# A new order of all steps of a fused four-layer graph network on eight cores

## The chip, the cores and the metric

The kernel runs on the 8 cores of one Trainium2 chip. Each core has its own engines: PE (TensorE, matmuls), DVE (VectorE), ACT (ScalarE), POOL (GpSimd) and SP (SyncE, which here issues loads). The metric is device time of the slowest core, in microseconds.

## The reference, cut to what matters

`x` is 32 samples of 256 x 512 in fp32, `adj` is 256 x 256. Four layers follow each other, each on the normalised rectified input and each added to it:

```python
h = relu(layernorm(x));  x = x + L0(h)   # attention over the 512 nodes, weights adj
h = relu(layernorm(x));  x = x + L1(h)   # gram matrices of h@W_lang and h@W_grav, mixed, masked by adj
h = relu(layernorm(x));  x = x + L2(h)   # adj.T * adj.T support matrix on h, plus bias
h = relu(layernorm(x));  x = x + L3(h)   # as L1, with its own W_lang, W_grav, W_V, W_O

# L0: q = wq.h, k = wk.h; att = softmax(leaky_relu(q_j + k_i)); out = relu(adj @ (h @ att.T) + bm)
# L1, L3: z_l = h@W_lang.T, z_g = h@W_grav.T, v = h@W_V.T
#   A_l = relu(cosine(z_l, z_l)) without the diagonal, A_g = exp(-|z_g - z_g'|^2 / 2 sigma^2) without the diagonal
#   K = w*rownorm(A_l*adj) + (1-w)*rownorm(A_g*adj);  out = (K @ v) @ W_O.T
```

## The kernel before, in words

The 32 samples are cut over the cores, four to a core, and every core has all matrices. A core takes its samples in two pairs. Of each pair one goes through the buffers of slot a and one through those of slot b; in the step names `a` and `b` are the first pair, `A` and `B` the second, the digit is the layer. To keep fp32 accuracy in fp16 matmuls, every operand is split into a high part (written on ACT) and a low part (written on DVE), and a product is three fp16 matmuls.

Steps named `W` prepare the matrices. `W1`, `W2`, `W3` are lang, grav and the product W_V x W_O ("vo") of layer 1; `W4`, `W5`, `W6` are vo, lang and grav of layer 3. `M` loads halves of a matrix, `PF` and `PR` are fp32 products on PE that make vo, `CO` copies them out, `MX` takes maxima of a part on DVE, `MF` the maximum over all parts, `MR` turns it into a row on PE, `SC` makes a power of two of it, `HI` and `LO` write the high and the low part.

The matrices of layer 3 are "late": there is no room to keep them in fp32. vo3 is stored to DRAM (`W4VO0`, `W4VO1`), and then all three are read in tiles of 128 x 512 through two buffers, once for the maxima (`LX`) and, when the scale is known, once more for the split (`LS`). A tile load waits until the tile two before it has been used. Their scale does not go over PE: `W3MF` is followed by `W3BC` on the load queue (L522 and L525), which stores the 128 x 3 maxima (1.5 KB) and loads them back into all partitions; `W3SC` on DVE waits for that load (L1301) and reads it (L1306).

The order of the work is written out by hand for each engine in `ORDER` (L42): one list for the loads that SP issues and one each for PE, ACT, DVE and POOL. Each engine runs its list from first to last (`run`, L461), and each step waits for semaphores of the steps that it needs; a step that waits holds all that stand behind it on its engine. Waits that depend on the order (how many maxima or splits are done) are counted from the lists.

Of the sample steps, those named below are: `BS`, `ST` row statistics (DVE) and the power of the variance (POOL, L1381); `H`, `N` the rectified and the plain normalised input (ACT; `H` on DVE is its low part); `QA` q and k, `AH` adj times h, `QK` rows of q and k, `UV`, `EV`, `EH`, `E` the exponentials, `AT` the attention, `RS`, `OM`, `OT` its scale and turn, `X` the sum of layer 0; `T` the turned input; `G`, `L` the projections on grav and lang; `GG`, `GL` the gram matrices; `DG`, `DL` their diagonals; `TG`, `TL` the turned halves; `CG`, `CL`, `EG` copies and the Gaussian; `RL`, `RW`, `BG`, `KL`, `K` the kernel matrix; `V` the values; `KT` its turn; `Y` the result of layers 1 and 3; `S` and `AB` the matmul and the bias of layer 2.

Of the kernel before, what the change touches and what calls it, by code (L numbers as in the profile page):

```python
# [40 lines left out]

ORDER = {  # L42
    "load": """
        W0M0 W0A W1M0 a0X b0X W0M1 W1M1 W2M0 W2M1 W3M0 W3M1 W4M0 W4M1 W5M0 W5M1 W5LX0 W5LX1 W5LX2 W5LX3 W6LX0
# [8 lines left out]
        a3V3 b3GG b3GL a3Y0 a3Y1 b3TG b3V0 A0AT0 b3TL b3RL A0AT1 A0AT2 A0AT3 b3V1 A0OT b3KT b3V2 b3V3 b3Y0
        b3Y1 A1T B0AT0 B0AT1 B0AT2 B0AT3 A1G0 B0OT A1G1 A1L0 A1L1 A1GG A1GL B1T A1TG A1V0 A1TL A1RL B1G0 B1G1
        A1V1 A1KT A1V2 A1V3 B1L0 A1Y0 A1Y1 B1L1 B1GG B1GL B1TG B1V0 B1TL B1RL A2S B1V1 B1KT B1V2 B1V3 B1Y0 A3T
        B1Y1 A3G0 A3G1 A3L0 B2S A3L1 A3GG A3GL B3T A3TG A3V0 A3TL B3G0 A3RL B3G1 B3L0 B3L1 B3GG B3GL A3V1 B3TG
        B3V0 B3TL B3RL B3V1 A3KT A3V2 A3V3 B3KT B3V2 B3V3 A3Y0 A3Y1 B3Y0 B3Y1""",
    "act": """
        W0C W0AD a0H0 a0N0 a0H1 a0N1 a0QK W0EX a0AH0 a0AH1 W3CO0 W3CO1 a0UV W1HI0 W1HI1 W3CO2 W3CO3 a0EV0
        a0EV1 W2HI0 a0EH0 a0EV2 a0EH1 a0EV3 a0EH2 b0H0 a0EH3 b0N0 W2HI1 W3HI0 W3HI1 W4CO0 b0H1 b0N1 a0OM0  # L60
        W4CO1 a0OM1 a0AT0 a0AT1 W4CO2 W0SH W4CO3 b0QK a1N0 b0AH0 a1N1 b0AH1 a1T0 a1T1 b0UV b0EV0 b0EV1 b0EH0
        b0EV2 b0EH1 b0EV3 b0EH2 b0EH3 a1G0 b0OM0 b0OM1 a1G1 b0AT0 b0AT1 A0H0 a1L0 A0N0 A0H1 A0N1 a1L1 b1N0
        b1N1 b1T0 b1T1 a1CG a1CL a1EG a1KL a1V0 B0H0 B0N0 B0H1 a1KT b1G0 a1V1 b1G1 b1L0 a2H0 a2N0 b1L1 W5HI0
        b1CG b1CL W5HI1 a2H1 a2N1 A0QK b1EG W5HI2 b1KL A0AH0 W5HI3 A0AH1 b1V0 b1KT b1V1 W6HI0 B0N1 W6HI1 A0UV
        B0QK W6HI2 a3N0 a3N1 W6HI3 a3T0 a3T1 B0AH0 b2H0 b2N0 b2H1 W4HI0 B0AH1 A0EV0 a3G0 A0EV1 b2N1 W4HI1 a3G1
        a3L0 b3N0 b3N1 a3L1 B0UV b3T0 b3T1 W4HI2 W4HI3 a3CG A0EH0 A0EV2 A0EH1 a3CL b3G0 A0EV3 b3G1 A0EH2 a3EG
        b3L0 a3KL A0EH3 a3V0 B0EV0 b3L1 a3KT a3V1 b3CG b3CL B0EV1 B0EH0 B0EV2 B0EH1 a3ST b3EG b3KL A0OM0 A0OM1
        b3V0 A0AT0 A0AT1 B0EV3 b3KT b3V1 A1N0 A1N1 A1T0 A1T1 B0EH2 B0EH3 B0OM0 B0OM1 b3ST B0AT0 B0AT1 A1G0
        A1G1 A1L0 B1N0 B1N1 A1L1 A1CG A1CL B1T0 B1T1 B1G0 A1EG A1KL B1G1 A1V0 A1KT A1V1 B1L0 B1L1 A2H0 A2N0
# [11 lines left out]
        b1V0 A0AH1 b1KT b1V1 W6LO0 A0Q W6LO1 B0H1 a3ST b1Y0 b1Y1 b2BS0 b2BS1 b2ST W6LO2 W6LO3 a3T0 a3T1 W4LO0
        B0QM B0AH0 b2H0 b2H1 B0AH1 b2S0 b2S1 A0E0 b3BS0 b3BS1 b3ST a3G0 B0Q a3G1 W4LO1 a3L0 a3L1 W3FA a3DG
        b3T0 b3T1 A0E1 W4LO2 W4LO3 a3DL A0E2 a3RW a3RL a3BG A0E3 a3K a3V0 b3G0 b3G1 b3L0 b3L1 B0E0 a3KT a3V1
        b3DG b3DL a3Y0 a3Y1 B0E1 b3RW A0E4 b3RL b3BG A0RS A0OM0 A0OM1 b3K b3V0 A0X0 A0X1 A1BS0 A1BS1 b3KT b3V1
# [1385 lines left out]
```

How the kernel before makes its waits and increments, by code:

```python
    def link(self, eng, ins, slot, sample):  # L118
        self.n[slot] += 1
        ins.then_inc(self[slot], 1)
        eng.wait_ge(self[slot], self.at(sample, self.n[slot]))
# [350 lines left out]
            def load(s, j, layer, n):  # L472
                if later(j):
                    sp.wait_ge(x1_done[s], x1_done.at(j, 0))
                sp.dma_start(xin[s][:], x_dram[2 * j + s]).then_inc(xin_landed[s], 16)
# [11 lines left out]
            def load_bias(s, j, layer, n):  # L488
                sp.wait_ge(c_landed, 16)
                sp.dma_start(bias_row[:], bias2.partition_broadcast(P)).then_inc(c_landed, 16)
# [7 lines left out]
                def step(s, j, k, part):  # L499
                    name = MATS[k + 1]
                    n = LATE_LOADS.index(of_matrix(kind, name, part))
                    if n > 1:
                        last = LATE_LOADS[n - 2]
                        m, p = MATS[int(last[1]) + 1], int(last[-1])
                        if last[2:4] == "LX" and kind == "LS":
                            sp.wait_ge(scaled, LATE_SET + 1)
                        elif last[2:4] == "LX":
                            sp.wait_ge(*max_of(of_matrix("MX", m, p)))
                        else:
                            sp.wait_ge(*low_of(m, p))
                    if name == "vo3":
                        sp.wait_ge(vo3_stored, 16 * 2)
                    sp.dma_start(late_tile[n % 2][:], late_matrices[name][part * P:(part + 1) * P, :]).then_inc(
                        late_landed[n % 2], 16)
```

## Time and profile before

| | us |
|---|---|
| median of 3 runs | 316.38 |
| lowest, highest | 315.51, 329.82 |
| the profiled execution | 317.4 |
| its span, slowest core (core 0) | 315.6 |
| spans of the eight cores | 311.6 to 315.6 |
| PE, DVE, ACT, POOL busy | 286.6, 228.7, 162.6, 40.9 |
| PE share of the span | 91% |

The span runs from the first to the last instruction of a core, the time of an execution is longer by what lies around it, here 1.8 us. Busy times of engines overlap. "PEclk" is the TensorE clock that was granted, as a share of 2.4 GHz. In rows of instructions a bracket at the end says how long the engine was idle before and what released it.

### The profile page before, as it was taken

To read this page: it belongs to the slowest core of one execution; us is meant where nothing else is said; L and a number is where in the kernel's file an instruction comes from. 1 tells how busy PE (TensorE), PEld (TensorE's weight loads), DVE (VectorE), ACT (ScalarE), POOL (GpSimd) and SP (SyncE) were. 2 spreads that over 40 slices of the span, in tenths; PEclk is the share of its full clock that TensorE was granted. 3 is DMA by queue.
4 is the path that set the end of the run, shared out by engine and by line. 5 is a ranking of instruction groups with operands and counts; after the bars stand their busy time and mean duration, and the time that the engine had idled before them with its cause. 6 is when DMAs were issued, how large, how long until landed. Compare 5 with 4: busy or idle time off the path is not lost.

```text
span 315.6 us, 5406 instructions; the slowest of 8 cores (311.6 to 315.6 us)
## 1 busy us (share of the span) xinstructions
PE 286.6 (91%) x2079; PEld 206.4 (65%) x2079; DVE 228.7 (72%) x624; ACT 162.6 (52%) x288; POOL 40.9 (13%) x61
## 2 busy tenths in 40 slices
...
GB/s 145 302 331 252 4 33 135 167 35 126 74 35 9 84 98 36 34 101 69 33 3 2 0 69 1 0 69 0 2 0 2 2 0 2 0 3 0 2 0 133
DMA packets 10377, 18.89 MB, mean 60 GB/s; under 512 B 1136, under 2 KB 1520, under 8 KB 10352
## 3 DMA queue, kind: packets, MB, share of 16 engines
...
## 4 chain that ended last, share of the span: by engine, by line
PE 59%; DVE 15%; issue 8%; DMA 7%; ACT 6%; POOL 3%; SPq 1%; DVEq 0%; ACTq 0%; POOLq 0%
PE bank_b L663 11%; PE bank_a L663 7%; PE bank_a L736 7%; PE bank_b L813 6%; PE bank_a L549 5%; DMA zz_a<-o 4%; PE bank_b L736 4%; PE bank_b L549 2%; DVE stats_a L1053 2%; DMA xin_b<-x 1%; POOL rstd_a L1381 1%; DVE stats_b L1053 1%; PE bank_a L707 1%; PE bank_b L609 1%; PE bank_a L609 1%
## 5 line engine op out<-in xcount | busy, mean ns | idle before, releaser
L663 PE MATMUL bank_a<-hT_a,w_grav_h 128*128 128x256 f16 x128 | 21.8, 273 | 0.7 <-ACT hT_a L933 0.7
L942 ACT ACTIVATE zz_b<-bank_b 128x512 f16<-128x512 f32 x16 | 9.4, 594 | 25.1 <-PE bank_b L663 25.1
L663 PE MATMUL bank_b<-hT_b,w_grav_h 128*128 128x256 f16 x128 | 21.9, 273 | 0.1
L663 PE MATMUL bank_a<-hT_a,w_lang_h 128*128 128x256 f16 x128 | 21.8, 273 | 0.0
L663 PE MATMUL bank_b<-hT_b,w_lang_h 128*128 128x256 f16 x128 | 21.8, 273 | 0.0
L736 PE MATMUL bank_b<-w_vo_h,hT_b 128*128 128x512 f16 x64 | 21.0, 379 | 0.0
L736 PE MATMUL bank_a<-w_vo_h,hT_a 128*128 128x512 f16 x64 | 21.0, 379 | 0.0
L1381 POOL TENSOR_TENSOR rstd_a<-var_in_a,minus_half 128x2 f32<-128x2 f32 x8 | 6.9, 867 | 101.2 <-DVE var_in_a L1064 101.2
L942 ACT ACTIVATE zz_a<-bank_a 128x512 f16<-128x512 f32 x16 | 9.4, 592 | 16.3 <-PE bank_a L663 16.3
L1381 POOL TENSOR_TENSOR rstd_b<-var_in_b,minus_half 128x2 f32<-128x2 f32 x8 | 6.7, 832 | 72.6 <-DVE var_in_b L1064 72.6
L663 PE MATMUL bank_a<-hT_a,w_lang_l 128*128 128x256 f16 x64 | 14.4, 273 | 0.0
L663 PE MATMUL bank_a<-hT_a,w_grav_l 128*128 128x256 f16 x64 | 14.4, 273 | 0.0
L663 PE MATMUL bank_b<-hT_b,w_lang_l 128*128 128x256 f16 x64 | 14.4, 273 | 0.0
L663 PE MATMUL bank_b<-hT_b,w_grav_l 128*128 128x256 f16 x64 | 14.4, 272 | 0.0
L813 PE MATMUL bank_b<-E_b 128*128 128x512 f32 x32 | 14.3, 596 | 0.0
L663 PEld LDWEIGHTS bank_a<-hT_a,w_grav_h 128*128 128x128 f16 x128 | 12.5, 98 | 2.5 <-issue 0.9
L663 PEld LDWEIGHTS bank_b<-hT_b,w_grav_h 128*128 128x128 f16 x128 | 12.5, 98 | 2.0 <-issue 0.4
L663 PEld LDWEIGHTS bank_b<-hT_b,w_lang_h 128*128 128x128 f16 x128 | 12.5, 98 | 1.9
L549 PE MATMUL bank_b<-vh_b,zz_b 128*128 128x512 f16 x32 | 10.2, 380 | 3.8 <-DVE zz_b L1227 3.8
L663 PEld LDWEIGHTS bank_a<-hT_a,w_lang_h 128*128 128x128 f16 x128 | 12.5, 98 | 1.5
L1147 DVE SCALAR_TENSOR_TENSOR zz_b<-bank_b,zz_b 128x512 f16<-128x512 f32 x16 | 11.0, 686 | 3.5 <-ACT zz_b L942 3.5
L1147 DVE SCALAR_TENSOR_TENSOR zz_a<-bank_a,zz_a 128x512 f16<-128x512 f32 x16 | 11.0, 685 | 2.7 <-ACT zz_a L942 2.6
...
## 6 DMA issues: line engine op xcount, KB each, us to landing
late_tile<-lang SPq DMA_DIRECT2D x8, 256.0 KB, 3.0
late_tile<-grav SPq DMA_DIRECT2D x8, 256.0 KB, 2.8
late_tile<-late_vo SPq DMA_DIRECT2D x8, 256.0 KB, 3.0
zz_a<-o SPq DMA_DIRECT2D x2, 512.0 KB, 11.3
xin_a<-x SPq DMA_DIRECT2D x2, 512.0 KB, 6.8
xin_b<-x SPq DMA_DIRECT2D x2, 512.0 KB, 7.8
E_b<-v SPq DMA_DIRECT2D x2, 512.0 KB, 12.5
E_b<-o SPq DMA_DIRECT2D x2, 512.0 KB, 12.8
```

The lines of the kernel that those rows point to most:

```text
L549: mm = pe.matmul(to, left(a, t), right(b, t), start=start and n == 0, stop=stop and n == len(sums) - 1, skip_group_check=shared)
L609: pe.matmul(bank[s][mt][:, 0:C + 1], left, PT[s][0][:, nt, 0:C + 1], start=nt == 0, stop=False)
L663: mm = pe.matmul(to, w[a][:, dt, et * P:(et + 1) * P], hT[s][part][:, dt, :], start=part == 0 and b == 0 and e == 0 and n == 0, stop=part ...
L707: mm = pe.matmul(to[:, nt * C + mt * P:nt * C + (mt + 1) * P], half[s][:, mt, nt * P:(nt + 1) * P], ident[:], is_transpose=True, start=Fal ...
L736: mm = pe.matmul(bank[s][1 + half][:], hT[s][a][:, dt, half * P:(half + 1) * P], w[b][:, dt, :], start=dt == 0 and a == b, stop=dt == DT - ...
L813: mm = pe.matmul(bank[1][product_bank(tile)][:], staging[wv][kt // 2][:, kt % 2, dt * P:(dt + 1) * P], staging[wo][kt // 2][:, kt % 2, :], ...
L942: act.activation(z[s][0][:, 2 * half:2 * half + 2, :], bank[s][b0 + half][:], ACT.Copy, scale=1.0 / H_SCALE).then_inc(zh_done[s], 1)
L1053: a = dve.bn_stats(stats[s][:, f, ct, :], (xin if f else xs)[s][:, ct, :])
L1147: dve.scalar_tensor_tensor(z[s][1][:, 2 * half:2 * half + 2, :], bank[s][b0 + half][:], 1.0 / H_SCALE, z[s][0][:, 2 * half:2 * half + 2, : ...
L1381: pool.tensor_tensor(rstd[s][:, f, :], var_in[s][:, f, :], minus_half[:], ALU.pow).then_inc(done[s], 1)
```

## The change

Only the five lists of `ORDER` change. Every step stays, with the same code, operands and waits; the steps stand in other places. A part of the diff:

```diff
     "load": """
-        W0M0 W0A W1M0 a0X b0X W0M1 W1M1 W2M0 W2M1 W3M0 W3M1 W4M0 W4M1 W5M0 W5M1 W5LX0 W5LX1 W5LX2 W5LX3 W6LX0
-        A0X W6LX1 W4VO0 W4VO1 W6LX2 W6LX3 B0X W4LX0 W4LX1 W4LX2 W4LX3 W3BC W5LS0 W5LS1 W5LS2 W0B W5LS3 W6LS0
+        W0M0 W0A a0X W1M0 b0X W2M0 W2M1 W0M1 W1M1 W3M0 W3M1 W4M0 W5LX0 W4M1 W5M0 W5M1 W5LX1 W5LX2 W5LX3 W6LX0
+        W6LX1 W6LX2 A0X W4VO0 W4VO1 W6LX3 W4LX0 W4LX1 W4LX2 W4LX3 W3BC W0B B0X W5LS0 W5LS1 W5LS2 W5LS3 W6LS0
         W6LS1 W6LS2 W6LS3 W4LS0 W4LS1 W4LS2 W4LS3""",
...
     "pe": """
-        W0WU W0TA W0MR W3PF2 W3PF1 W3PF0 W3PR0 a0QA a0AH0 a0AH1 W3PR1 W3PR2 a0QK W1MR W3PR3 W4PR0 W4PR1 a0AT0
-        a0AT1 W2MR a0AT2 a0AT3 W4PR2 a0OT W4PR3 b0QA b0AH0 b0AH1 a1T b0QK a1G0 a1G1 b0AT0 b0AT1 b0AT2 b0AT3
-        b0OT a1L0 a1L1 a1GG b1T a1GL a1TG a1V0 a1TL a1RL a1V1 b1G0 a1KT a1V2 a1V3 b1G1 a1Y0 a1Y1 b1L0 b1L1
-        b1GG b1GL b1TG b1V0 b1TL b1RL A0QA A0AH0 a2S A0AH1 b1V1 b1KT b1V2 b1V3 A0QK b1Y0 b1Y1 B0QA B0AH0 B0AH1
-        a3T a3G0 a3G1 b2S B0QK a3L0 a3L1 a3GG b3T a3GL b3G0 b3G1 a3TG a3V0 a3TL a3RL a3V1 b3L0 b3L1 a3KT a3V2
+        W0WU W0MR W0TA W3PF1 W3PF2 W3PF0 a0QA a0AH0 a0AH1 W3PR0 a0QK W3PR1 W3PR2 W1MR W3PR3 a0AT0 a0AT1 W4PR0
+        W2MR a0AT2 a0AT3 W4PR1 a0OT W4PR2 W4PR3 a1T b0QA b0AH0 b0AH1 a1G0 b0QK a1G1 a1L0 b0AT0 b0AT1 b0AT2
+        b0AT3 b0OT a1L1 a1GG a1GL a1TG a1V0 a1TL a1RL b1T a1V1 b1G0 a1KT a1V2 a1V3 b1G1 a1Y0 a1Y1 b1L0 b1L1
+        b1GG b1GL b1TG b1V0 b1TL b1RL a2S A0QA b1V1 b1KT b1V2 b1V3 A0AH0 b1Y0 b1Y1 a3T A0AH1 B0QA B0AH0 A0QK
+        B0AH1 b2S a3G0 a3G1 a3L0 a3L1 B0QK a3GG a3GL b3T a3TG a3V0 a3TL a3RL a3V1 b3G0 b3G1 b3L0 a3KT a3V2
...
     "act": """
-        W0C W0AD a0H0 a0N0 a0H1 a0N1 a0QK W0EX a0AH0 a0AH1 W3CO0 W3CO1 a0UV W1HI0 W1HI1 W3CO2 W3CO3 a0EV0
-        a0EV1 W2HI0 a0EH0 a0EV2 a0EH1 a0EV3 a0EH2 b0H0 a0EH3 b0N0 W2HI1 W3HI0 W3HI1 W4CO0 b0H1 b0N1 a0OM0
-        W4CO1 a0OM1 a0AT0 a0AT1 W4CO2 W0SH W4CO3 b0QK a1N0 b0AH0 a1N1 b0AH1 a1T0 a1T1 b0UV b0EV0 b0EV1 b0EH0
+        W0C W0AD W0EX a0H0 a0N0 a0H1 a0N1 a0QK a0AH0 b0H0 a0AH1 b0N0 b0H1 W3CO0 a0UV a0EV0 a0EV1 W0SH a0EH0
+        a0EV2 a0EH1 W3CO1 W3CO2 W3CO3 W1HI0 a0EV3 a0EH2 W1HI1 W2HI0 W2HI1 a0EH3 b0N1 a0OM0 a0OM1 a0AT0 a0AT1
+        W3HI0 W4CO0 W4CO1 W3HI1 a1N0 a1N1 W4CO2 W4CO3 a1T0 a1T1 b0QK b0AH0 b0AH1 a1G0 A0H0 b0UV b0EV0 b0EV1
...
     "dve": """
-        W0MF W0SC a0BS0 a0BS1 a0ST W0AD b0BS0 b0BS1 a0H0 a0H1 a0QM W1MX0 W1MX1 a0AH0 a0AH1 W2MX0 W2MX1 W1MF
-        a0Q W3MX0 W1SC W1LO0 W1LO1 W3MX1 a0E0 b0ST a0E1 W2MF a0E2 a0E3 W2LO0 W2SC a0E4 b0H0 W5MX0 W2LO1 a0RS
-        a0OM0 W3LO0 a0OM1 W5MX1 W5MX2 a0X0 a0X1 b0H1 a1BS0 a1BS1 a1ST W3LO1 W5MX3 A0BS0 b0QM A0BS1 b0AH0 b0AH1
-        A0ST b0Q a1T0 a1T1 W1FA b0E0 b0E1 b0E2 b0E3 W6MX0 b0E4 W6MX1 b0RS b0OM0 b0OM1 a1G0 W6MX2 b0X0 b1BS0
-        b0X1 b1BS1 a1G1 b1ST a1L0 a1L1 B0BS0 B0BS1 B0ST a1DG W6MX3 W4MX0 a1DL b1T0 b1T1 a1RW a1RL a1BG a1K
-        W4MX1 a1V0 W4MX2 a1KT a1V1 W4MX3 W3MF B0H0 A0H0 A0H1 a1Y0 a1Y1 a2BS0 a2BS1 a2ST W3SC b1G0 b1G1 b1L0
-        b1L1 b1DG W5LO0 b1DL W5LO1 b1RW b1RL b1BG A0QM a2H0 a2H1 W5LO2 a2S0 a2S1 a3BS0 b1K a3BS1 W5LO3 A0AH0
+        W0MF W0SC a0BS0 a0BS1 a0ST b0BS0 b0BS1 W0AD a0H0 a0H1 b0ST a0QM W1MX0 W1MX1 a0AH0 a0AH1 b0H0 a0Q W2MX0
+        W2MX1 W1MF a0E0 W1SC a0E1 a0E2 W3MX0 W3MX1 W2MF W5MX0 a0E3 W1LO0 W2SC a0E4 W5MX1 W1LO1 W2LO0 a0RS
+        a0OM0 a0OM1 W5MX2 b0H1 W5MX3 a0X0 a0X1 a1BS0 a1BS1 a1ST W6MX0 W6MX1 W2LO1 W3LO0 W3LO1 W6MX2 A0BS0
+        A0BS1 A0ST a1T0 a1T1 b0QM b0AH0 b0AH1 W6MX3 b0Q W1FA a1G0 W4MX0 b0E0 b0E1 b0E2 b0E3 W4MX1 b0E4 a1G1
+        b0RS b0OM0 b0OM1 W4MX2 W4MX3 W3MF b0X0 a1L0 b1BS0 b0X1 a1L1 a1DG b1BS1 b1ST a1DL a1RW a1RL a1BG b1T0
+        b1T1 a1K a1V0 W3SC B0BS0 B0BS1 b1G0 B0ST a1KT a1V1 A0H0 A0H1 W5LO0 W5LO1 a1Y0 a1Y1 a2BS0 a2BS1 a2ST
+        W5LO2 B0H0 b1G1 b1L0 b1L1 b1DG B0H1 W5LO3 b1DL a2H0 a2H1 b1RW b1RL b1BG b1K a2S0 a2S1 a3BS0 a3BS1 b1V0
+        b1KT b1V1 a3ST W6LO0 W6LO1 A0QM b1Y0 b1Y1 b2BS0 b2BS1 b2ST A0AH0 A0AH1 W6LO2 A0Q a3T0 b2H0 b2H1 W6LO3
...
     "pool": """
-        W0CO a0ST W0OF W0SQ b0ST a1ST A0ST W0SL b1ST B0ST a1DL a2ST b1DL a2AB0 a2AB1 a3ST b2ST b2AB0 b2AB1
+        W0CO a0ST b0ST W0OF W0SQ W0SL a1ST A0ST b1ST a1DL B0ST a2ST b1DL a2AB0 a2AB1 a3ST b2ST b2AB0 b2AB1
```

In the second half of the lists (from a3G on) the same steps stand with neighbours exchanged: on PE the attention of B stands ahead of A1T, on DVE and ACT single steps of the two samples change places.

## Rows read from the trace of the kernel before

**Rows 1.** The page: the chain that ended last, by engine.
```profile
PE 59%; DVE 15%; issue 8%; DMA 7%; ACT 6%; POOL 3%; SPq 1%; DVEq 0%; ACTq 0%; POOLq 0%
```
**Rows 2.** Stretches of the span (us): busy time of each engine, clock, queues.
```profile
core 0: us, PE busy (x) PEld busy (x) DVE busy (x) ACT busy (x) POOL busy (x), PEclk, DMA share, GB/s
12.20:31.00 18.80, 16.32 (x84) 8.79 (x83) 14.00 (x31) 8.88 (x19) 4.09 (x5) 1.00 0.94 301
40.00:80.00 40.00, 36.53 (x297) 28.22 (x295) 36.22 (x93) 30.64 (x51) 4.78 (x7) 1.00 0.33 99
80.00:100.40 20.40, 20.11 (x147) 14.19 (x146) 17.56 (x53) 9.14 (x18) 1.58 (x3) 1.00 0.13 40
100.40:128.00 27.60, 19.42 (x135) 13.10 (x134) 17.52 (x49) 11.14 (x20) 4.50 (x5) 0.81 0.34 65
107.70:114.00 6.30, 6.11 (x35) 4.48 (x36) 3.72 (x12) 1.59 (x4) 0.00 (x0) 0.54 0.27 93
123.30:128.00 4.70, 4.65 (x20) 2.73 (x21) 4.37 (x8) 0.59 (x1) 0.00 (x0) 0.64 0.24 59
128.00:155.00 27.00, 25.19 (x211) 18.66 (x209) 21.72 (x51) 18.86 (x34) 6.50 (x8) 1.00 0.24 59
155.00:316.00 161.00, 150.82 (x1147) 111.32 (x1144) 112.14 (x331) 73.61 (x137) 16.62 (x22) 1.00 0.05 16
```
**Rows 3.** PE in order of time (start, length): three starts after a wait.
```profile
107.69 0.61 PE L683 MATMUL bank_b<-zz_b 128*128 128x128 f16 x4 [4.81 <-DVE zz_b L1151]
...
123.35 1.53 PE L549 MATMUL bank_a<-h_a,adj_h 128*128 128x512 f16 x4 [2.65 <-DVE h_a L1077]
...
141.12 0.27 PE L663 MATMUL bank_a<-hT_a,w_grav_h 128*128 128x256 f16 x1 [0.72 <-ACT hT_a L933]
```
**Rows 4.** DVE in order of time: W3MF and the first row of W3SC.
```profile
94.67 0.17 DVE L1293 TENSOR_REDUCE abs_max<-part_max 128x3 f32<-128x12 f32 x1 [0.29 <-DVE part_max L1274]
...
105.43 0.66 DVE L1306 TENSOR_REDUCE scratch<-late_rows 128x3 f32<-128x384 f32 x1 [5.03 <-DMA late_rows<-late_abs_max]
```
**Rows 5.** DMA issues of the run: size of one, median us to landing.
```profile
late_tile<-late_vo SPq DMA_DIRECT2D x8, 256.0 KB, 3.0
...
xin_b<-x SPq DMA_DIRECT2D x2, 512.0 KB, 7.8
E_b<-v SPq DMA_DIRECT2D x2, 512.0 KB, 12.5
...
late_vo<-hT_b SPq DMA_DIRECT2D x1, 512.0 KB, 4.3
...
late_rows<-late_abs_max SPq DMA_DIRECT2D x1, 192.0 KB, 5.5
late_abs_max<-abs_max SPq DMA_DIRECT2D x1, 1.5 KB, 5.0
```
**Rows 6.** SP's load queue in order of time: the first tile of vo3.
```profile
75.46 0.40 SPq L514 DMA_DIRECT2D late_tile<-late_vo  x1
```
**Rows 7.** PE in order of time: first halves of vo1, W3PR0, first row of a1G0.
```profile
10.84 5.42 PE L813 MATMUL bank_b<-zz_a,t_ln_a 128*128 128x512 f32 x12
18.16 1.98 PE L813 MATMUL bank_b<-zz_a 128*128 128x512 f32 x4 [1.91 <-DMA zz_a<-o]
...
59.09 0.27 PE L663 MATMUL bank_a<-hT_a,w_grav_h 128*128 128x256 f16 x1
```
**Rows 8.** ACT in order of time: the first row of a0UV.
```profile
28.38 0.20 ACT L890 ACTIVATE ea_a<-qd_a 128x4 f32<-128x4 f32 x1 [2.66 <-DVE qd_a L1098]
```
**Rows 9.** Groups by line, shapes apart: busy us, mean ns, idle before.
```profile
L813 PE MATMUL bank_b<-E_b 128*128 128x512 f32 x32 | 14.3, 596 | 0.0
...
L1274 DVE TENSOR_REDUCE part_max<-late_tile 128x1 f32<-128x512 f32 x12 | 8.0, 678 | 0.0
...
L1333 DVE SCALAR_TENSOR_TENSOR w_lang_l<-late_tile,scale,w_lang_h 128x512 f16<-128x512 f32 x4 | 3.0, 748 | 0.0
```
**Rows 10.** POOL in order of time: the power of the variance, twice.
```profile
53.15 1.65 POOL L1381 TENSOR_TENSOR rstd_a<-var_in_a,minus_half 128x2 f32<-128x2 f32 x1 [14.35 <-DVE var_in_a L1064]
...
58.89 0.69 POOL L1381 TENSOR_TENSOR rstd_a<-var_in_a,minus_half 128x2 f32<-128x2 f32 x1 [3.81 <-DVE var_in_a L1064]
```

More of the change, by code:

```diff
@@ L53 @@
[L53 to L57, printed above, removed]
```

44 lines of the change are left out of this document (24 added, 20 removed).

## The prediction

> **What bounds the kernel now.** I read the chain that ended last, then stretches of the span by engine, then the PE's own waits in order of time, then the DVE and the load queue at the longest of them. The chain [rows 1] is mostly PE, so the kernel is a line of matmuls with holes, and an order can win only the holes and what the clock loses behind them. The stretches [rows 2] show where they are: from 155 us on the PE works 150.8 of 161 us, and about 4 us of the rest are the last sums and stores; between 80 and 100 us it is full. The holes lie between 103 and 128 us. The PE's rows [rows 3] give them: 4.81 us for the low parts of sample b's projections (b1G and b1L on DVE), and 2.65 us for a2H on DVE. Behind both the granted clock was 0.54 and 0.64 of 2.4 GHz [rows 2], so at 1.2 GHz for nearly all of the first and most of the second stretch.
>
> The DVE [rows 4] explains the first hole. W3MF (the maxima of the late matrices) is done at 94.8 us; SP then writes 1.5 KB out and reads it back broadcast, 5.0 and 5.5 us [rows 5], and W3SC, which stands on DVE ahead of b1G0, b1G1, b1L0 and b1L1, waits 5.03 us until 105.43. Nothing of those four needs the scale; they are only queued behind it.
>
> The times of the new order below are estimates: I walked the four lists side by side, each step at the length of its rows before, each waiting for its releaser and for the step ahead of it, with nothing added for the hand-off.
>
> **Part 1, the late scale.** The new order finds W4MX0 to W4MX3 and W3MF ahead of b0X0 and puts W3SC behind a1V0. How early that is: W4VO1 is issued after W4CO3, some 53 us; the store takes what the stores of before took, 4.3 us [rows 5], so W4LX0 leaves at 57.6 and lands at 60.6 (3.0 us each [rows 5]); before it left at 75.46, behind W6LX3 and B0X [rows 6]. DVE reaches W4MX0 at about 63.5 (behind a1G0), W4MX1 behind b0E3 at 69, so W4LX3 lands at 72.2, and W4MX3 is reached at 72.5: slack 2.9 us at the first, 0.3 us at the last. W3MF at 73.2, plus 5.0 and 5.5 us and the queueing, gives the row maxima at 84. W3SC is reached at 88. So the wait goes, with some 4 us to spare. B0X now stands behind W3BC and the bias in the load queue: it leaves at about 79, needs 7.8 us by the median of the two such loads [rows 5], lands at 87, and B0BS0 comes at 89. Price nothing, cover 2 us. The worth: 4.81 us, and the clock: the PE was busy 6.11 us at 0.54, which is 6.11 x 0.46 = 2.8 us lost [rows 2]. Sum 7.6 us. Bounds 2.6 (if half the hole returns as DVE work and the clock still falls) and 7.6.
>
> **Part 2, a2S.** a2H0 and a2H1 move on DVE ahead of b1RW, b1RL and b1BG. The hole before the second part of a2S was 2.65 us, and 4.65 us of PE work ran at 0.64: 1.7 us [rows 2, 3]. Sum 4.3, bounds 1.5 (the b1K that b1KT waits for is 1.3 us later by the two a2H) and 4.3. b1K has b1V1, a2S and A0QA in front of b1KT, about 4.5 us of PE, as cover.
>
> **Part 3, the front.** x of sample a is loaded one place earlier and o1's first half one later. The queues moved 301 GB/s [rows 2], so 0.52 MB is 1.7 us: the first halves of the product (5.42 us from 10.84 [rows 7]) start near 12.3, which also hides W0TA behind W0MR. The halves of lang1 go ahead of the second halves of v1 and o1, which land near 21; W3PR0 now stands behind a0QA and a0AH, so the wait of 1.91 us [rows 7] has other work in it. a0QK stands ahead of W3PR1 and W3PR2 (together 3.4 us), so the ACT begins a0UV near 25 and not at 28.38 [rows 8]. From there the PE is the bound: W3PR3, the attention of a and four tiles of vo3 at 3.6 us each (14.3 us in all [rows 9]) bring W4PR3 to its end at 51.6; a1T follows at once, and a1G0 starts near 55.8, against 59.09 [rows 7]: 3.3 us. New on PE: b0QA, which needs W4CO3, is now behind a1N0 and a1N1 on ACT, 52.6 as before. This lead does not last: DVE was busy 36.2 of the 40 us from 40 to 80 [rows 2], and ahead of a2ST it now also has W3SC (1.2), b1G0 (0.9), W5LO0 and W5LO1 (0.75 each [rows 9]) less B0H0 (0.7): 2.9 us. DVE's idle of 80 to 100.4 was 2.8 us [rows 2], so part fits. Lead at a2ST: between 3.3 - 2.9 = 0.4 and 3.3; I take 1.7, as some waits in there are for PE and ACT and cannot be filled.
>
> **Part 4, the weights of layer 3.** W5LS0 leaves at 89 and not behind a W3SC of 105.43 [rows 4], so every late load and split (0.75 us on DVE [rows 9]) comes about 17 us earlier; W6LO3 is ahead of b2S0 on DVE and a3G0 no longer competes with it. The PE's 0.72 us before a3G0 [rows 3] and the rest of 27.00 - 25.19 = 1.8 us idle of 128 to 155 [rows 2] may go, but b2S now stands ahead of a3G0 with only a3T, A0QK and five short steps behind b1Y1 to cover the norm of b2, and A0QK waits for A0AH1 on ACT. I take 0, bounds -2 and +1.8. The second half, from 155 us, keeps its order but for neighbours that change places: 0, bounds -2 and +2.
>
> **Part 5, what is late next.** DVE. Between 100.4 and 155 it works 17.5 + 21.7 = 39.2 us [rows 2], without the 2.9 moved 36.3; the steps above ask that this stretch shrinks from 54.6 to about 42.7 us. At the share of 128 to 155 (21.72 of 27.00, 80%) 36.3 us of work take 45.4: 2.7 us more than asked; at the 90% of 40 to 80 us they fit. I take the nearer row, -2.7; bounds -6 and 0.
>
> A smaller thing on the path: POOL's rstd took 1.65 us at 53.15 while DVE split a weight, and 0.69 at 58.89 [rows 10]. Behind a1ST now stand W6MX0 and W6MX1 (one source, 0.68 us [rows 9]), behind a3ST W6LO0 and W6LO1 (two sources): one gains 0.9, the other may lose as much. I take 0. The Trainium skill (GPSIMD Engine Reference, Key points) says that POOL shares its SBUF interfaces with VectorE and suffers from instructions with two SBUF inputs. That speaks against the second of these places, and by the rule alone the sum would be 1 us smaller.
>
> **The sum:** 1.7 + 7.6 + 4.3 + 0 - 2.7 = 10.9 us. The profiled execution took 317.4 us with a span of 315.6; 317.4 - 10.9 = 306.5. It stands 1.0 us above the median of the three runs, 316.38, so the median becomes 305.5.
>
> **The rivals.** (a) DVE is the bound earlier than I say: the front lead falls to 0.4, the a2S hole stays as wait for b1K, and of part 1 only the hole goes. 0.4 + 4.8 + 0 = 5.2 us, 311. For it: DVE at 90% for 40 us. Against: its idle of 54.6 - 39.2 = 15.4 us between 100.4 and 155. (b) The change does not do what it says: the row maxima are still late at W3SC. For it: 0.3 us slack at W4MX3 and three loads in a row in front of the pair. Part 1 is lost but the rest stays: 10.9 - 7.6 = 3.3, 313. It needs 4 us of delay. The Trainium skill (DMA: Bandwidth & Descriptors, Anatomy of one DMA) gives about 2 us fixed plus bytes over 436 GB/s for a transfer; by it the pair would take some 4.5 us. The rows say 10.5 for the pair, and I go by them. (c) Slower: the round trips of vo3. W4MX0 and W4MX3 now hold DVE ahead of b0E0 and b0X0; if a tile takes 12.5 us, as the loads of v3 did while the queues moved 301 GB/s [rows 2, 5], and not 3.0, W4MX0 waits 12.5 - 3.0 - 2.9 = 6.6 and W4MX3 12.5 - 3.0 - 0.3 = 9.2 us, all b steps behind them, and the clock falls as in rows 2, 2.8 us. 15.8 + 2.8 - 10.9 = 7.7, 324. It decides from a trip t with 2(t - 3.0) - 3.2 + 2.8 = 10.9, which is 8.7 us. Against: from 40 to 80 us the queues moved 99 GB/s [rows 2].
>
> **How the numbers follow.** The forecast 0.72, (a) 0.16, (b) 0.08, (c) 0.04. The forecast's own range comes from the bounds of the two largest doubts: 10.9 + 1.6 (part 3) + 2.7 (part 5) = 15.2 gives 301.2, and 10.9 - 1.3 - 3.3 = 6.3 gives 310; the other bounds mostly cancel. I say 301.5 to 310. To leave no more than 2 in 10 out it must take in (a) and the beginning of (b): 301.5 to 313. Within 2% is 310.1 to 322.7 (about what a measurement of this kernel tells from no change). Faster: all but a little of the forecast, 0.68, and a third of (a), 0.06: 0.74. Slower: (c), 0.04. The rest 0.22.
>
> **What would show it.** W3SC's first row without idle before it, at 85 to 90 us; W3MF near 73; PE rows of b1GG directly behind b1L1 near 101, with the clock at 1.00 in 100 to 125; no wait for h_a before a2S; a1G0 near 56; ea_a near 25; PE busy of the whole as before. Wrong would be: DVE rows waiting for late_tile at 60 to 73, an idle of DVE for xin_b at 89, or PE holes for zz_b in 100 to 140 that add to more than 5 us.

## The result and the profile after

The changed kernel took 306.87 us (median of 4 runs, 306.52 to 308.09), the kernel before 315.51 us (315.20 to 316.38) beside it: a ratio of 0.9727, 95% interval 0.9686 to 0.9768. The profiled execution took 307.0 us against 317.4 of before. (In some executions of either kernel the cores of one die, or some of both, run at a lower granted clock over the whole span; these cores are left out of every comparison here.)

The page of the kernel after: its span, the busy time of the engines, and the chain that ended last. Before, the chain was 59% PE and 15% DVE [rows 1].

```profile
span 305.3 us, 5406 instructions; the slowest of 8 cores (296.9 to 305.3 us)
...
PE 283.5 (93%) x2079; PEld 203.2 (67%) x2079; DVE 228.4 (75%) x624; ACT 163.4 (54%) x288; POOL 38.8 (13%) x61
...
PE 49%; DVE 29%; issue 6%; DMA 6%; ACT 4%; POOL 2%; SPq 1%; DVEq 0%; POOLq 0%; ACTq 0%
```

Stretches of the slowest core, core 3, after (us; busy time of PE, PEld, DVE, ACT, POOL; granted clock; share and GB/s of the queues), to be read against [rows 2]:

```profile
core 3: us, PE busy (x) PEld busy (x) DVE busy (x) ACT busy (x) POOL busy (x), PEclk, DMA share, GB/s
9.00:12.20 3.20, 0.84 (x6) 0.63 (x6) 2.48 (x8) 1.06 (x4) 0.00 (x0) 0.91 1.02 304
12.20:16.00 3.80, 3.66 (x5) 1.60 (x6) 2.46 (x12) 1.95 (x3) 0.89 (x2) 0.50 1.02 335
16.00:20.00 4.00, 4.00 (x8) 1.69 (x7) 2.18 (x7) 0.98 (x2) 1.62 (x4) 0.69 1.04 349
...
40.00:80.00 40.00, 37.14 (x284) 27.61 (x283) 36.67 (x89) 25.00 (x42) 1.80 (x4) 1.00 0.38 106
...
98.00:125.00 27.00, 25.43 (x188) 15.94 (x185) 24.01 (x64) 15.96 (x28) 6.30 (x7) 1.00 0.17 54
125.00:145.00 20.00, 18.95 (x177) 15.49 (x178) 18.59 (x49) 15.51 (x27) 4.75 (x6) 1.00 0.20 61
```

Where the change aimed, the clock is now 1.00 and the PE works 25.43 of 27 us. But in a place where before had none on its slowest core there is a loss at 1.2 GHz, at 12 to 20 us. The waits of the PE in order of time (core 3) from the projections of group b on; they answer to [rows 3]:

```profile
104.94 0.38 PE L683 MATMUL bank_b<-zz_b 128*128 128x128 f16 x4 [0.15 <-ACT zz_b L942]
105.78 0.61 PE L687 MATMUL bank_b<-zz_b 128*128 128x256 f16 x4 [0.45 <-DVE zz_b L1151]
...
111.50 0.43 PE L717 MATMUL bank_b<-ident,rsl_b 128*128 128x128 f32 x2 [0.31 <-POOL rsl_b L1389]
111.77 0.38 PE L549 MATMUL bank_a<-h_a,adj_h 128*128 128x512 f16 x1
...
121.58 0.39 PE L549 MATMUL bank_b<-vh_b,zz_b 128*128 128x512 f16 x1 [0.36 <-DVE zz_b L1227]
125.04 0.87 PE L637 MATMUL bank_a<-ident,t_ln_a 128*128 128x128 f32 x6 [0.27 <-ACT t_ln_a L849]
133.91 1.04 PE L549 MATMUL bank_b<-h_b,adj_h 128*128 128x512 f16 x4 [0.97 <-DVE h_b L1077]
```

The 4.81 us before b1GG are 0.15, and a2S (111.77) starts without a wait where it had 2.65. Why, is on DVE (core 3; [rows 4] before) and in the load queue ([rows 6]):

```profile
76.81 0.69 DVE L1274 TENSOR_REDUCE part_max<-late_tile 128x1 f32<-128x512 f32 x1 [1.04 <-DMA late_tile<-late_vo]
77.79 0.17 DVE L1293 TENSOR_REDUCE abs_max<-part_max 128x3 f32<-128x12 f32 x1 [0.29 <-DVE part_max L1274]
...
91.58 0.66 DVE L1306 TENSOR_REDUCE scratch<-late_rows 128x3 f32<-128x384 f32 x1
...
92.90 1.29 DVE L1053 BATCH_NORM_STATS2 stats_b<-xin_b 128x6 f32<-128x512 f32 x2
```

```profile
60.45 12.37 SPq L514 DMA_DIRECT2D late_tile<-late_vo  x4
77.98 0.32 SPq L522 DMA_DIRECT2D late_abs_max<-abs_max  x1
80.23 0.32 SPq L525 DMA_DIRECT2D late_rows<-late_abs_max  x1
...
81.07 0.43 SPq L476 DMA_DIRECT2D xin_b<-x  x1
```

W3SC has no idle before it, and the statistics of B0X (92.90) do not wait for their load either. W3SC starts at 91.58 us here and at 84.2 to 87.8 on the other seven cores.

**The cores differ.** The run's time is that of the slowest core, so I read six marks on all eight, as medians over the cores, and on the slowest core of each kernel (core 0 before, core 3 after):

```
us                        median core         slowest core
                          before   after      before   after
first ea_a (a0UV)          27.55   23.05       28.38   26.96
a1G0 starts                58.27   54.86       59.09   58.78
W3MF                       93.64   72.48       94.67   77.79
b1GG starts               106.50   99.34      107.69  104.94
layer-3 product of a      152.93  139.55      154.73  145.82
last DVE work ends        311.34  296.51      313.12  302.71
```

Split at a1G0 and at the layer-3 product of a (a3GG), the median core gained 3.4 + 10.0 + 1.5 = 14.8 us (rounded) and the slowest 0.3 + 8.6 + 1.5 = 10.4 us. The rest of this study asks for the three parts, and for the 4.4 us between the two columns.

Each column is one execution, and the one of the kernel before (317.4 us) was its longest. By the spans of all the executions on record the median core took 312.2 us in the kernel before (28 executions) and 300.3 us in the changed one (four): 11.9 us apart, where this pair has 15.0. The slowest core took 313.4 and 305.2 us, 8.2 apart, where the pair has 10.3. Five runs below have the front of the kernel before and reach a1G0 at 57.1 to 57.9 us on the median core, not at 58.27. So some 3 us of the median core's 14.8, about 1 of them ahead of a1G0, are this pair and not the change.

### The profile page after: what moved, and what is told of

It is laid out like the page before. It is cut to its first block, busy times and chain, and to the rows that moved or that the text cites. A ratio compares the mean times of both kernels' runs of the same rounds, so it can differ in the third digit from the quotient of the medians.

```text
span 305.3 us, 5406 instructions; the slowest of 8 cores (296.9 to 305.3 us)
## 1 busy us (share of the span) xinstructions
PE 283.5 (93%) x2079; PEld 203.2 (67%) x2079; DVE 228.4 (75%) x624; ACT 163.4 (54%) x288; POOL 38.8 (13%) x61
## 4 chain that ended last, share of the span: by engine, by line
PE 49%; DVE 29%; issue 6%; DMA 6%; ACT 4%; POOL 2%; SPq 1%; DVEq 0%; POOLq 0%; ACTq 0%
PE bank_b L663 9%; PE bank_a L663 7%; PE bank_a L736 5%; PE bank_a L549 4%; PE bank_b L736 3%; PE bank_b L813 3%; DMA zz_a<-o 3%; PE bank_b L549 3%; DVE stats_a L1053 2%; DVE part_max L1274 2%; PE bank_a L691 2%; DMA xin_a<-x 2%; DMA late_tile<-late_vo 1%; DVE stats_b L1053 1%; DVE w_lang_l L1333 1%
## 5 line engine op out<-in xcount | busy, mean ns | idle before, releaser
L1147 DVE SCALAR_TENSOR_TENSOR zz_a<-bank_a,zz_a 128x512 f16<-128x512 f32 x16 | 10.9, 684 | 4.8 <-ACT zz_a L942 4.8
## 6 DMA issues: line engine op xcount, KB each, us to landing
zz_a<-o SPq DMA_DIRECT2D x2, 512.0 KB, 12.2
```

The lines of the kernel that those rows point to most:

```text
L1147: dve.scalar_tensor_tensor(z[s][1][:, 2 * half:2 * half + 2, :], bank[s][b0 + half][:], 1.0 / H_SCALE, z[s][0][:, 2 * half:2 * half + 2, : ...
```

## Experiments

All are edits of the lists in `ORDER` (but for the length of the warm-up); no step is taken out. "Median core" below is the end of the last DVE work in the one execution that was traced, 311.3 us before and 296.5 after. The ratios rest on several executions and are the firmer figure: by the spans named above the 311.3 is some 2 us too long.

**The parts of the middle, one by one, in the kernel before.** First W3SC alone, moved on DVE from behind a2ST to behind b1DG:

```diff
-a2ST W3SC b1G0 b1G1 b1L0 b1L1 b1DG
+a2ST b1G0 b1G1 b1L0 b1L1 b1DG W3SC
```

> The kernel before with one step moved: W3SC stands on DVE behind b1DG and no longer ahead of b1G0. Theory (the step was only in the way): the DVE wait moves behind b1DG, b1GG starts near 103 instead of 107.7 with the clock at 2.4 GHz. But ACT still runs W5HI0, which waits for a tile loaded after W3SC, ahead of b1CG, and DVE runs W5LO0 ahead of b1DL, so the chain of b1 is held at 109.6 + 0.7 by ACT: only 1 to 2 us of the time go, 314 to 315. Rival (the place on DVE is all of it): 7.6 us go, 308 to 309.

Measured: ratio 0.9958 (0.9932 to 0.9984), 1.3 us less, as the theory said; median core 308.2 us. b1GG started at 101.0 us instead of 106.5, and the PE's next waits were

```profile
109.41 1.11 PE L707 MATMUL bank_b<-ident,zz_b 128*128 128x128 f32 x4 [5.13 <-ACT zz_b L951]
119.69 1.24 PE L549 MATMUL bank_a<-h_a,adj_h 128*128 128x512 f16 x4 [2.01 <-DVE h_a L1077]
```

The hole moved by one step: b1CG on ACT stands behind W5HI0, which needs the scale. Second, the weight steps around it as well (W5HI0 to 2 on ACT behind b1KL, W5LO0 and 1 on DVE behind b1BG):

> As the run before it, and W5HI0, W5HI1, W5HI2 on ACT stand behind b1KL, W5LO0 and W5LO1 on DVE behind b1BG, so that nothing of b1 is queued behind the late tiles. Theory: the hole of 4.81 us and the 2.8 us of slow clock behind it go, 308.5 to 311. Rival (the gain comes from the whole late chain being some 17 us earlier, not from its place in the queue): at most 1 us goes, since W3MF is where it was, 315 to 316.

Measured: 0.9893 (0.9854 to 0.9931), 3.4 us less, median core 306.8: more than the rival gave and less than the theory. The first hole is gone and two others have grown:

```profile
113.72 1.89 PE L549 MATMUL bank_a<-h_a,adj_h 128*128 128x512 f16 x4 [2.96 <-DVE h_a L1077]
121.81 0.83 PE L746 MATMUL bank_b<-ident,zz_b 128*128 128x128 f32 x4 [3.15 <-DVE zz_b L1220]
```

Third, part 2 alone: a2H0 and a2H1 on DVE ahead of b1RW.

```diff
-b1RW b1RL b1BG A0QM a2H0 a2H1 W5LO2
+a2H0 a2H1 b1RW b1RL b1BG A0QM W5LO2
```

> The kernel before with a2H0 and a2H1 on DVE ahead of b1RW, alone. Theory: the hole of 2.65 us before the second part of a2S and the slow clock behind it (1.7 us) go, b1RW starts 0.3 us later: 3 to 4.3 us less, 311.5 to 313. Rival (the hole comes back as a wait of b1KT for b1K): 0 to 1 us, 315 to 316.

Measured: 0.996 (0.9924 to 0.9996), 1.3 us less, median core 306.7: the rival's sign and a time between the two. The wait for h_a is gone, and what was in part 2 "cover" was not enough in this order: b1KT waits for b1K.

```profile
105.04 0.40 PE L683 MATMUL bank_b<-zz_b 128*128 128x128 f16 x4 [3.97 <-DVE zz_b L1151]
122.58 1.08 PE L746 MATMUL bank_b<-ident,zz_b 128*128 128x128 f32 x4 [1.83 <-DVE zz_b L1220]
```

Fourth, the second and the third together:

> Both edits of the two runs before it together on the kernel before. Theory: the parts add, 8 to 11 us less, 305 to 308, so the eight moved steps give most of what the whole new order gives. Rival (DVE becomes the bound and eats the second): no better than the first alone, 308.5 to 311.

Measured: one execution, 313.6 us, median core 307.2: no better than either, far from the theory's 305 to 308 and above the rival's range too. One wait of the PE took it all; the second fence has the two waits of DVE on the way there:

```profile
122.13 1.12 PE L746 MATMUL bank_b<-ident,zz_b 128*128 128x128 f32 x4 [6.27 <-DVE zz_b L1220]
```

```profile
116.98 0.75 DVE L1333 SCALAR_TENSOR_TENSOR w_lang_l<-late_tile,scale,w_lang_h 128x512 f16<-128x512 f32 x1 [2.88 <-ACT w_lang_h L1031]
118.96 0.75 DVE L1250 SCALAR_TENSOR_TENSOR xs_a<-bank_a,l_unscale,xs_a 128x512 f32<-128x512 f32 x1 [1.22 <-POOL xs_a L1409]
```

DVE waits for the high part of a late tile of layer 3, then for POOL, which waits for the bias, whose load stands behind these tiles in the queue. Fifth, I moved these three too, still with the row maxima as late as before (the bias directly behind W3BC, b1K directly behind b1BG, W5HI2 and 3 later on ACT):

```diff
-W3BC W5LS0 W5LS1 W5LS2 W0B W5LS3
+W3BC W0B W5LS0 W5LS1 W5LS2 W5LS3
...
-b1DG W5LO0 b1DL W5LO1 b1RW b1RL b1BG A0QM a2H0 a2H1 W5LO2 a2S0 a2S1 a3BS0 b1K a3BS1
+b1DG W3SC b1DL a2H0 a2H1 b1RW b1RL b1BG b1K W5LO0 W5LO1 A0QM W5LO2 a2S0 a2S1 a3BS0 a3BS1
```

> The kernel before, with W3SC and the ScalarE and VectorE work around it placed late as in the run with both edits (W3SC behind b1DG, W5HI0 to 2 and W5LO0, 1 late, a2H0 and a2H1 ahead of b1RW), and three more moves: the bias tile W0B is issued right behind W3BC, b1K goes directly behind b1BG on VectorE, and W5HI2 and W5HI3 stand behind b1KT and b1V1 on ScalarE. Theory: what kept the run with both edits at its time was the wait before the next matmul on the zz_b tile of b1K (6.27 us), made of three small causes in a row (the late tile W5LO2, the bias load behind other tiles, b1K's place). With those moved, the late chain's price of 4 to 7.6 us comes out: about 304 to 307 us. Rival, the late row maxima themselves must come earlier: the hole goes on to the next late tile or DMA, at or above 311 us. Sign in the trace: idle of TensorE between 105 and 125 us under 2.5 us by the theory, 4 us or more by the rival.

Measured: 310.72 us beside 314.97 of before, 0.9876 (0.9852 to 0.9901), median core 305.4. Neither expectation in full: the time lies just under the rival's 311, and the sign is the rival's, over 4 us of wait:

```profile
124.32 0.32 PE L592 MATMUL bank_a<-ident,qm_a 128*128 128x128 f32 x1 [5.14 <-DVE PTl_a L1084]
```

```profile
118.07 0.75 DVE L1333 SCALAR_TENSOR_TENSOR w_lang_l<-late_tile,scale,w_lang_h 128x512 f16<-128x512 f32 x1 [2.79 <-ACT w_lang_h L1031]
```

The hole went on to the next step behind a late tile. From a1G0 to a3GG the median core took 94.7 us before, 89.1 here and 84.7 after. So moving everything around the late scale wins 5.6 of the 10.0 us. By the spans of all executions it is 4.4 us (307.7 against 312.2 on the median core). That the rest needs the chain itself to be early is argued, not shown: the largest wait left here, 5.14 us, hangs on a late tile, but no run has the new order with a late chain, and the other steps moved in this stretch were not tried one by one.

**The front taken back.** The changed kernel with the first nine loads and the first fifteen PE steps of before:

```diff
-W0M0 W0A a0X W1M0 b0X W2M0 W2M1 W0M1 W1M1
+W0M0 W0A W1M0 a0X b0X W0M1 W1M1 W2M0 W2M1
...
-W0WU W0MR W0TA W3PF1 W3PF2 W3PF0 a0QA a0AH0 a0AH1 W3PR0 a0QK W3PR1 W3PR2
+W0WU W0TA W0MR W3PF2 W3PF1 W3PF0 W3PR0 a0QA a0AH0 a0AH1 W3PR1 W3PR2 a0QK
```

> The changed kernel with the first nine loads and the first fifteen TensorE steps in the order of the kernel before. Theory (part 3 of the prediction): the front's gain of 3.3 us is in these places, so a1G0 on the median core goes from 54.9 back to about 58 us and the spans grow by 1.5 to 3.3 us, less what the slack at a2ST takes in. Rival: the order of the front gives nothing once the late chain is out of the way (slack behind it takes all), the spans grow by under 1 us.

Measured: one execution, 309.55 us; median core 302.4, slowest 305.3. a1G0 of the median core is at 59.2 (54.9 after), from there to a3GG it takes 85.7 us (84.7 after, 94.7 before). So most of the middle's gain is there without the front: 9.0 us in this pair. The theory holds: the front gives 4.3 us at a1G0 on the median core, and nothing of it is lost behind (4.7 us of span, against the four executions of the changed kernel). But 59.2 is later than any run with the whole front of before (57.1 to 58.3): the mixture has a wait of 3.30 us before W1MR (29.68 us on core 5) that before did not have. Against those runs the front's lead at a1G0 is 2.2 to 3.4 us. On the slowest core it gives little: 2.5 us of end, 0.4 of a1G0 (59.2 to 58.8).

**The start of the slowest core.** The changed kernel's start in order of time, PE and then the first row of DVE, on core 0 and then on core 3:

```profile
8.10 0.38 PE L804 MATMUL bank_b<-ident,abs_max 128*128 128x128 f32 x2
8.32 0.60 PE L792 MATMUL bank_a<-ident,adj_sb 128*128 128x128 f32 x4
9.90 5.42 PE L813 MATMUL bank_b<-zz_a,t_ln_a 128*128 128x512 f32 x12 [0.97 <-DMA zz_a<-o]
...
6.46 0.69 DVE L1284 TENSOR_REDUCE abs_max<-adj_sb 128x1 f32<-128x512 f32 x1 [6.46 <-DMA adj_sb<-adj]
```

```profile
9.61 0.40 PE L804 MATMUL bank_b<-ident,abs_max 128*128 128x128 f32 x2 [2.53 <-DVE abs_max L1286]
9.85 0.60 PE L792 MATMUL bank_a<-ident,adj_sb 128*128 128x128 f32 x4
12.34 8.45 PE L813 MATMUL bank_b<-zz_a,t_ln_a 128*128 128x512 f32 x12 [1.89 <-DMA zz_a<-o]
...
8.71 0.69 DVE L1284 TENSOR_REDUCE abs_max<-adj_sb 128x1 f32<-128x512 f32 x1 [8.71 <-DMA adj_sb<-adj]
```

The same load, issued at the same place, lands 2.25 us later on core 3. The PE idles twice, the clock falls (0.50 in 12.2 to 16 us), and the twelve half products take 8.45 us instead of 5.42. The idle time alone does not say on which core it falls. adj landed late on four cores. Core 1 waited 2.04 and 1.49 us and fell, core 7 waited 1.90 and 1.58 and did not; core 1's stretch and then core 7's:

```profile
12.20:16.00 3.80, 3.80 (x6) 1.52 (x5) 3.32 (x12) 2.25 (x4) 0.90 (x2) 0.57 0.97 316
```

```profile
12.20:16.00 3.80, 3.80 (x10) 1.65 (x10) 3.34 (x13) 2.01 (x3) 0.90 (x2) 1.00 0.97 299
```

In the four executions of the changed kernel it was core 3, 6, 7 and 6 that was slowest, with spans of 304.8 to 306.4 us where the median core had about 300. Three edits of the first PE work tried to mend it, one of them in two sizes, and one edit of the loads. W0TA ahead of W0MR:

> The changed kernel with W0TA ahead of W0MR in the order, nothing else: the first transposes no longer wait for the row maxima on VectorE (hole of 2.53 us at 9.6 us on core 3). Theory: that hole is gone, and with it the clock loss of the slowest core, whose ea_a comes near 23 us; spans of all cores 297 to 301 us. Rival: the clock falls in the wait for the load of o (1.89 us on core 3, 5.42 us on others) just the same, slowest core's span 303 to 306 us.

Measured: 307.37 us; core 2 was slowest (305.6), with a clock of 0.69 in 12.2 to 16 us. No effect, as the rival said: the PE waits for the same tile either way. (The 5.42 us of the expectation is the length of the twelve half products; the waits for o on the other cores were 0.38 to 1.58 us.) More warm-up, 60 transposes instead of 34:

```diff
-                for k in range(34):
+                for k in range(60):
```

> The changed kernel with 60 instead of 34 warm-up transposes ahead of the first real work of TensorE, nothing else. Theory: the slowest core lost its clock at the start (granted 0.50 in 12.2 to 16 us and 0.69 in 16 to 20 us, after holes of 2.53 and 1.89 us with light work between), and a TensorE that is kept busier there keeps its clock: the slowest core's first ea_a comes near 23 us instead of 27, its span near 301 and the median run about 303 to 304 us. Rival, the start is set by the loads and not by the clock: ea_a of the slowest core unchanged or late by the added transposes (up to 2 us), time 306.5 to 308.5 us.

Measured: 305.87 us beside 314.97 of before, 0.9702 (0.9675 to 0.9729). On core 3, where adj landed early this time (6.46 us), the PE waits for nothing ahead of the half products; its first rows, and two stretches:

```profile
2.73 7.51 PE L784 MATMUL bank_b<-ident 128*128 128x128 f32 x55
10.08 0.38 PE L804 MATMUL bank_b<-ident,abs_max 128*128 128x128 f32 x2
```

```profile
12.20:16.00 3.80, 3.80 (x9) 1.34 (x8) 3.40 (x13) 1.92 (x6) 0.89 (x2) 1.00 1.01 338
16.00:20.00 4.00, 2.31 (x35) 1.89 (x35) 2.81 (x8) 1.69 (x4) 1.19 (x3) 0.89 1.04 347
```

The clock stays up at 12 to 16 us on all eight cores, also on the four where adj landed at 8.4 to 8.7 us and the wait for o was 0.45 to 1.16 us. The cores lie close (spans 299.4 to 303.1), but every core starts late: ea_a of the median core 25.5 us instead of 23.1, its end 299.5 instead of 296.5 (span 301.5 against 300.3 over all executions). What the slowest gains the others pay; its ratio and that of the changed kernel overlap. With 46:

> The changed kernel with 46 warm-up transposes instead of 34. With 34 they end near 7.1 us on core 3, and then TensorE idles 2.53 us; with 60 the drop to 0.50 in 12 to 16 us was gone, but the first work of every core started later and ea_a of the median core went from 23.05 to 25.46 us. Theory: 46 end near 8.5 us, just behind the row maxima of a core whose adj tile lands at once and ahead of those of a late one, so the slow cores keep their clock and the others lose under 1 us: ea_a of the median core 23.0 to 24.2 us, slowest span 300 to 302.5 us, median run 302.5 to 305 us. Rival, whatever the warm-up saves on one core it delays on the others: 305.5 to 307.5 us as with 34 and with 60.

Measured: ratio 0.9716 (0.964 to 0.9793), two executions, 305.82 and 307.52. The median core lost only 0.5 us at ea_a, as expected, but on core 2 adj was not there before 9.26 us and the clock was 0.50 again. So 46 do not cover the worst load; the times are the rival's. Last of this kind, fewer half products ahead of a0QA:

```diff
-W3PF1 W3PF2 W3PF0 a0QA a0AH0 a0AH1 W3PR0
+W3PF1 W3PF2 a0QA a0AH0 a0AH1 W3PF0 W3PR0
```

> The changed kernel with W3PF0 (four of the twelve first-half matmuls) behind a0AH1 instead of ahead of a0QA. Theory: on a core that lost its clock the twelve take 8.45 us and hold a0QA back by 3.5 us; with eight of them a0QA starts 2.8 us earlier there, the slowest core's span falls to about 303 us, and on the cores at full clock, where a0QA waits for h_a until 16.31 us anyway, a hole of about 1.5 us opens ahead of it and the four matmuls (1.8 us) come back later: their ea_a 0 to 1.8 us later. Median run 304.5 to 306.5 us. Rival, the clock: the new hole before a0QA costs the other cores their clock as well, 307 to 309 us.

Measured: one execution, 307.62 us, ea_a of the median core 25.3 us: 2.3 later, more than the 1.8 of the four matmuls, with no gain at the slowest (305.9). The time is the rival's, and so is the sign: behind the new wait for h_a the clock was 0.62, 0.59 and 0.74 in 16 to 20 us on cores 0, 6 and 7. And the load of v1 and o1 ahead of x of sample a:

```diff
-W0M0 W0A a0X W1M0 b0X
+W0M0 W0A W1M0 a0X b0X
```

> The changed kernel with the load W1M0 (vo and o tiles that the first-half matmuls read) ahead of a0X. Theory: the wait for zz_a of o ahead of these matmuls (0.97 us on core 0, 1.89 us on core 3) goes, but xin_a lands later by about as much, so the statistics of group a start later; ea_a moves by under 0.5 us on the median core and the spans of all cores lie within 1 us of those of the changed kernel. Rival: the hole was what let the clock fall, the slowest span 300 to 302 us.

Measured, on cores 2 to 5, those with a granted clock above 0.98: ea_a at 25.3 to 26.6 us and spans 302.1 to 303.4, against 21.5 to 27.0 and 296.9 to 305.3 after. The time of the whole (324.56 and 326.00 us in two executions) can't be compared. It is a loss of some 3 us on the middle of the cores, which my "under 0.5" did not see: x of sample a is what the front hangs on. But the clock at 12 to 16 us was 1.00 on all eight cores (at 16 to 20 us, behind a wait for h_a, it was 0.81 to 0.88 on cores 2 to 4), and their ea_a lay 2.3 us apart (24.4 to 26.7), as in the kernel before (2.4) and not as in the changed one (5.5). So, as far as one execution can show it, the exchange of a0X and W1M0 is what sets the cores apart: the quick ones gain 3 us by it, the slowest nothing. Whether the slowest span of this run is shorter stays open.

**The second half taken back.** The steps of A1 to B3 in the relative order of before:

> The changed kernel with the steps of the second half (A1 to A3 and B1 to B3) in the relative order of the kernel before. The prediction put the second half at nothing; on the median core it took 158.4 us from the layer-3 product of group a to the end before and 157.0 us after. Theory: that 1.5 us lies in the order of these steps, so the stretch goes back to 158 to 158.5 us and the spans grow by 1 to 2 us. Rival: it comes from what was already done ahead of that point and not from the order, the stretch stays at 157 us and the spans within 0.5 us.

Measured: one execution, 308.44 us. From a3GG to the end each of the eight cores took 158.4 us before, and this one 158.0 (six of eight), the changed kernel 156.9 (seven of eight). So 1.1 of the 1.5 us are the order of these steps. Two of the waits that are there again:

```profile
227.80 0.66 PE L707 MATMUL bank_b<-ident,zz_b 128*128 128x128 f32 x4 [0.41 <-ACT zz_b L951]
...
254.87 1.04 PE L549 MATMUL bank_b<-h_b,adj_h 128*128 128x512 f16 x4 [0.53 <-DVE h_b L1077]
```

The changed kernel has 0.30 us at the first place and nothing at the second. Over the whole stretch this run's PE waits 0.83 us more (core 1 of both). The other 0.4 us stays open; A0 and B0 kept their new places in this run.

## Why the prediction came out as it did

**The total** (10.9 us forecast, 10.4 between the profiled executions, 8.6 between the medians) is made of terms that were not all of the right size. On the slowest core of each profile the front came 1.4 us under its term (0.3 for 1.7), the middle 0.6 under (8.6 for 9.2) and the second half 1.5 over (1.5 for 0). That errors of opposite sign met is luck, and so is that the forecast started from the longest execution of the kernel before.

**Part 1, the late scale: the mechanism holds.** W3MF was put at 73.2 (72.5 on the median core), W3SC at 88 (86.3), the row maxima at 84. The slack at W4MX3 was not 0.3 but less than nothing on core 3 (a wait of 1.04 us, none on the other seven); it did not reach W3SC. The first transfer took 2.2 us there and not 5.0, the second 5.4. Over the eight cores the pair took 7.5 to 12.2 us and W3SC waited on none; the cover I put at 4 us was smallest on core 5, where the rows landed at 83.8 and W3SC began at 85.3. B0X left at 81.1 and was covered, as said.

**Part 2, a2S: right in the whole, wrong as a term.** 7.6 and 4.3 us stand in the sum as if each came by itself. In the kernel before they do not: alone, part 1 gave 1.1% and part 2 0.4%, and together no more (1.2% with three more moves). Each hole hid the next one that waits behind the same late chain. They come, 9.0 us of 11.9, in the order where W4MX and W3MF are early, as the run with the front of before shows; which of that order's steps it takes beside those two was not tried. The sentence that b1K had 4.5 us of cover was right in the new order only (no wait at L746 between 98 and 125 us); in the order of before it had a wait of 1.83 us.

**Part 5, DVE.** I took 2.7 off since DVE would be late. 7.6 + 4.3 - 2.7 = 9.2, measured 9.0 without the front and 10.0 with it on the median core, 8.6 on the slowest. The size fits this pair, the share did not: DVE worked 24.01 + 18.59 = 42.60 of the 47 us from 98 to 145, 91% and not 80%. The waits that were left there add to 2.5 us, 1.8 of them for DVE.

**Part 3, the front: the term that failed.** "This lead does not last" was wrong. On the median core the lead at a1G0 was 3.4 us in this pair (forecast 3.3; 2.2 to 3.0 against the five other runs with the front of before), a0UV began at 23.05 where I had 25, and with the front taken back the lead came out at the end in full. And it fell away where I did not look, on the slowest core, 0.3 us: I had walked the start with the rows of one core at full clock, where the first halves take 5.42 us [rows 7]. So +1.7 stood for 2 to 4 us on the median core and for +0.3 on the one that sets the time. W0TA behind W0MR, which I had as free, was free: the run with it ahead changed nothing. The gain hangs on a0X ahead of W1M0, and only cores whose loads land early have it: on a core whose adj and o land late the PE idles twice before the halves and can lose its clock. With this exchange taken back ea_a of the quickest core is 24.4 and not 21.5 us, of the slowest 26.7 and not 27.0.

The kernel before spread less (last DVE work at 309.1 to 313.1 us, against 294.4 to 302.7 after), and it spread less from the start: ea_a lay 2.4 us apart on its cores and 5.5 apart after. It was not the wait for the row maxima that held its cores together. The run with the front of before (one execution) has no such wait, and its spans lie 3.4 us apart (304.4 to 307.8), where the kernel before has 3.6 (median of 28 executions) and the changed one 6.8 to 8.4 (four). A late start can be made up too: core 2 of before had a clock of 0.68 in 12.2 to 16 us and still ended first of all, at 309.1.

**Part 4.** Layer 3's weights: 0, within the 1.8 allowed; b2S, named as thinly covered, waits 0.97 us. The second half was put at 0 and gave 1.5, inside its bounds of -2 and +2; 1.1 of it is the order of its steps.

**POOL.** Put at 0, and its two ends are both in the trace. The power took 0.72 us at 51.84, beside the row maxima of a late tile (one source), 1.65 before [rows 10]; beside a split with two sources it took 1.12:

```profile
102.23 0.75 DVE L1333 SCALAR_TENSOR_TENSOR w_lang_l<-late_tile,scale,w_lang_h 128x512 f16<-128x512 f32 x1
...
102.40 1.12 POOL L1381 TENSOR_TENSOR rstd_a<-var_in_a,minus_half 128x2 f32<-128x2 f32 x1 [5.82 <-DVE var_in_a L1064]
...
122.03 1.13 POOL L1381 TENSOR_TENSOR rstd_a<-var_in_a,minus_half 128x2 f32<-128x2 f32 x1 [7.99 <-DVE var_in_a L1064]
...
127.19 0.69 POOL L1381 TENSOR_TENSOR rstd_b<-var_in_b,minus_half 128x2 f32<-128x2 f32 x1 [3.75 <-DVE var_in_b L1064]
```

By the rule of the Trainium skill (GPSIMD Engine Reference, Key points) on two SBUF inputs, the trace agrees: 1.12 and 1.13 us beside two-source splits, 0.69 and 0.72 beside instructions with one source in SBUF. So the place behind a1ST gains 0.9 us, as said, and the two with splits (a2ST and a3ST, 0.69 and 0.70 us before) cost 0.4 each and not 0.9.

**The rivals.** (a), DVE the bound, would have left a lead of 0.4 and the a2S hole. The hole is not in the trace; the lead is that small on the slowest core (0.3 at a1G0), but from its start and not from DVE. (b) did not happen, by 1.4 us on the tightest core. (c) needed round trips of 8.7 us; they took 2.5 us by the median of the eight loads of vo3 on the slowest core.
